# A seven-stage audio tower kernel: TensorE's visits in another order, small splits and norm statistics on GpSimd

### What does this kernel compute?

```python
def cross_attn(xcat):                       # called for (origin, emap) and (origin, lbp)
    xn = layernorm(xcat) * ln_g + ln_b
    x1, x2 = jnp.split(xn, 2, axis=0)
    q, k, v = x1 @ Wq.T + bq, x2 @ Wk.T + bk, x2 @ Wv.T + bv      # 8 heads of 8 features
    attn = softmax(einsum('bhid,bhjd->bhij', q, k) * dim ** -0.5)
    return merge_heads(einsum('bhij,bhjd->bhid', attn, v)) @ Wo.T + bo
h = out_oe + out_ol
# second attention, one head of 64 features, masked where q[:,:,0] or k[:,:,0] is 0
h = h + attn(layernorm(h))
# one expert of 32 per row, chosen by argmax of the router; expert: 64 -> 16 -> 64
idx = argmax(xf @ router_w.T + router_b)
h = h + relu(relu(xf @ W1[idx] + b1[idx]) @ W2[idx] + b2[idx])    # xf = layernorm(h)
```

### What was edited?

On TensorE the eight half visits of the value product (`pv`, line 386) become four whole ones, in slots 2, 6, 8 and 12. The transposes of the shift rows of side 0 move from slot 11 to slot 8, behind the value product there. The second attention's `o2` product moves ahead of the first expert layer in slot 10, and the second expert layer goes from slot 13 to slot 14, its transpose from 14 to 15. The four operations that split the maxima move from VectorE to GpSimd, and so do the mean and the variance of the three norms; there the sum of squares plus 64 eps is used without division, and the factor 8 (`ROOT_D`) is put back when ScalarE copies the transposed rows. ScalarE's order follows TensorE's.

```diff
@@ tensor
-            def pv(g, kt, c, k):
+            def pv(g, c, k):
...
+                for kt in range(R):
+                    for j in range(4):
...
                     if slot == 2 and on("D"):
-                        pv(3, 0, d, kd)
+                        pv(3, d, kd)
...
-                    if slot == 3 and on("D"):
-                        pv(3, 1, d, kd)
...
-                    if slot in (6, 7) and on("C"):
-                        pv(0, slot - 6, c, kc)
+                    if slot in (6, 8, 12) and on("C"):
+                        pv((6, 8, 12).index(slot), c, kc)
...
+                    if slot == 8 and on("B"):
+                        wait(pe, sh_low[0], b + 1)
+                        if on("C"):
+                            wait(pe, shT_taken[1], c + 1)
+                        if on("D"):
+                            wait(pe, onT_taken, d + 1)
+                        shift_turn(0)
...
-                    if slot in (9, 11) and on("C"):
-                        pv(1, (slot - 9) // 2, c, kc)
                     if slot == 9 and on("D"):
                         wait(pe, onT_taken, d + 1)
+                        if on("B"):
+                            wait(pe, shT_taken[0], b + 1)
...
                     if slot == 10:
+                        if on("E"):
+                            wait(pe, p2T_taken, e + 1)
+                            ... o2 product ...
                         if on("F"):
                             wait(pe, ohT_taken, f + 1)
                             expert_in(0)
-                        if on("E"):
-                            ... o2 product ...
                     if slot == 11:
...
-                        if on("B"):
-                            wait(pe, sh_low[0], b + 1)
...
-                            shift_turn(0)
...
-                    if slot in (13, 15) and on("C"):
-                        pv(2, (slot - 13) // 2, c, kc)
-                    if slot == 13 and on("F"):
+                    if slot == 14 and on("F"):
                         wait(pe, relu_done[1], f + 1)
...
@@ scalar
-                        act.copy(x3_rows[0:D], m0[0:D, 0:NT]).then_inc(x3T_taken, 1)
+                        act.activation(x3_rows[0:D], m0[0:D, 0:NT], ACT.Copy, scale=ROOT_D).then_inc(x3T_taken, 1)
...
+                    if slot == 8 and on("B"):
+                        shift_take(0, b)
...
-                    if slot == 11 and on("B"):
-                        shift_take(0, b)
@@ vector
             def max_pair(u, b):
...
+                if pair == 0:
+                    wait(dve, sh_rest1[side], b)
...
-            def norm_mean, norm_var, split_high, split_rest, split_mid, split_low and their calls
@@ gpsimd
             def norm_center(ln, src, xc, sq, st, groups, b):
+                pool.wait_ge(ln["summed"], b + 1)
+                pool.tensor_tensor(st[:, 1], st[:, 0], minus_mean[:].to_broadcast([P, groups]),
+                                   ALU.mult).then_inc(ln["mean"], 1)
...
             def norm_scale(ln, xc, xn, st, groups, b, read):
+                pool.wait_ge(ln["sumsq"], b + 1)
+                pool.tensor_tensor(st[:, 3], st[:, 2], eps_sum[:].to_broadcast([P, groups]),
+                                   ALU.add).then_inc(ln["var"], 1)
...
+            def shift_split(side, b):
+                nm = neg_max[:, side].rearrange("p r (m g) -> p r m g", g=PAIRS)
+                rest = sh_rest[:, side].rearrange("p r (m g) -> p r m g", g=PAIRS)
+                high, mid, low = [sh_parts[:, side, :, :, i, :] for i in range(3)]
+                whole = one[:].unsqueeze(2).unsqueeze(3).to_broadcast([P, R, 2, PAIRS])
+                pool.wait_ge(max_done[PAIRS - 1], unit_count(side * HEADS + HEADS - 1, b))
+                wait(pool, shT_ready[side], b)
+                pool.tensor_tensor(high, nm, whole, ALU.mult).then_inc(sh_high[side], 1)
+                pool.wait_ge(sh_high[side], b + 1)
+                pool.tensor_tensor(rest, nm, high, ALU.subtract).then_inc(sh_rest1[side], 1)
+                pool.wait_ge(sh_rest1[side], b + 1)
+                pool.tensor_tensor(mid, rest, whole, ALU.mult).then_inc(sh_mid[side], 1)
+                pool.wait_ge(sh_mid[side], b + 1)
+                pool.tensor_tensor(low, rest, mid, ALU.subtract).then_inc(sh_low[side], 1)
             def iteration(t, k, live):
+                if on("C"):
+                    shift_split(1, c)
...
                 if on("N"):
                     norm_center(ln1, x_in[:], xc1, sq1, st1, 3 * R, n)
                     norm_scale(ln1, xc1, xn1, st1, 3 * R, n, xT_q_ready)
+                if on("B"):
+                    shift_split(0, b)
```

More of the change, by code:

```diff
@@ L48 @@
 SCALE = 0.125
+ROOT_D = 8.0
 SHIFT = 48
@@ L111, in audio_tower_kernel @@
         minus_half = sb("minus_half", [P, 1])
+        minus_mean = sb("minus_mean", [P, 1])
+        eps_sum = sb("eps_sum", [P, 1])
+        one = sb("one", [P, 1])
+        gain8 = sb("gain8", [D, 1])
         rank_sb = sb("rank_sb", [P, EXPERTS])
@@ L349, in _ @@
             pe.wait_ge(consts_loaded, 16 * N_CONST_DMAS)
-            pe.wait_ge(rows_set, 5 + 2 * BUFS)
-            pe.wait_ge(zeros_set, 2 + BUFS)
+            pe.wait_ge(rows_set, 6 + 2 * BUFS)
+            pe.wait_ge(zeros_set, 5 + BUFS)
             pe.wait_ge(id16_ready, 1)
@@ L384, in exp_pair @@
                 last.then_inc(exp_scores[pair], 1)
-            def pv(g, kt, c, k):
+            def pv(g, c, k):
                 side, half = g // 2, g % 2
-                if kt == 0:
-                    wait(pe, exp_done[(4 * g + 3) % HEADS // 2], unit_count(4 * g + 3, c))
-                if kt == 0 and g == 0:
+                wait(pe, exp_done[(4 * g + 3) % HEADS // 2], unit_count(4 * g + 3, c))
+                if g == 0:
                     wait(pe, v_taken, c + 1)
                     wait(pe, o_taken, c)
[L395 to L402, removed]
+                for kt in range(R):
+                    for j in range(4):
+                        head = 4 * half + j
+                        last = pe.matmul(o_bank[32 * j:32 * j + 32, side * NT:(side + 1) * NT],
+                                         v_aug[k][:, side * R + kt, head, :], probs[:, head, kt, :],
+                                         start=(half == 0 and kt == 0), stop=(half == 1 and kt == R - 1),
+                                         skip_group_check=True)
+                last.then_inc(pv_done[g], 1)
             def transpose_tiles(dst, src, n):
@@ L532, in iteration @@
                     if slot == 10:
-                        if on("F"):
-                            wait(pe, ohT_taken, f + 1)
-                            expert_in(0)
                         if on("E"):
@@ L542, in iteration @@
                             last.then_inc(o2_ready, 1)
+                        if on("F"):
+                            wait(pe, ohT_taken, f + 1)
+                            expert_in(0)
                     if slot == 11:
@@ L587, in iteration @@
                         transpose_tiles(m2, xn1[:, 0:R, :], R).then_inc(xT_q_ready, 1)
-                    if slot == 14 and on("F"):
-                        wait(pe, outT_taken, f + 1)
-                        pe.transpose(m0[0:P, 0:R * D], outT[:], id32[:]).then_inc(out_ready, 1)
                     if slot == 15 and on("D"):
@@ L597, in iteration @@
                         transpose_tiles(m1, xn2, R).then_inc(x2T_ready, 1)
+                    if slot == 15 and on("F"):
+                        wait(pe, outT_taken, f + 1)
+                        pe.transpose(m0[0:P, 0:R * D], outT[:], id32[:]).then_inc(out_ready, 1)
             def shift_turn(side):
@@ L626, in _ @@
             act.wait_ge(consts_loaded, 16 * N_CONST_DMAS)
-            act.wait_ge(rows_set, 5 + 2 * BUFS)
-            act.wait_ge(zeros_set, 2 + BUFS)
+            act.wait_ge(rows_set, 6 + 2 * BUFS)
+            act.wait_ge(zeros_set, 5 + BUFS)
             act.wait_ge(a2_ready, 1)
@@ L704, in iteration @@
                     if slot == 10:
-                        if on("F"):
-                            expert_relu(0, f)
                         if on("E"):
@@ L710, in iteration @@
                             act.copy(o2T[:], m2[:, 0:NT]).then_inc(o2_taken, 1)
-                    if slot == 11 and on("B"):
-                        shift_take(0, b)
+                        if on("F"):
+                            expert_relu(0, f)
                     if slot == 12 and on("F"):
@@ L719, in iteration @@
                         act.activation(x1T[0:D, 1:3].rearrange("p s c -> p (s c)"), m1[0:D, 0:2 * NT], ACT.Identity,
-                                       bias=gb_sb[:, 1:2], scale=gb_sb[:, 0:1]).then_inc(xT_kv_taken, 1)
-                    if slot == 13 and on("F"):
+                                       bias=gb_sb[:, 1:2], scale=gain8[:]).then_inc(xT_kv_taken, 1)
+                    if slot == 14 and on("F"):
                         wait(act, outT_ready, f + 1)
```

(39 more changed lines are left out.)

### What did one profiled run look like?

The page is one execution under the profiler, slowest core; times in us unless marked ns, Lnnn a source line. Parts: engine busy times, 40 slices in busy tenths (PEclk is TensorE's granted clock), DMA queues, the critical chain, the costliest instruction groups (busy, mean ns, idle before and its releaser), DMA issues.

```text
span 1513.0 us, 42029 instructions
## 1 busy us (share of the span) xinstructions
PE 1448.8 (96%) x14274; PEld 904.3 (60%) x14274; DVE 1164.3 (77%) x3285; ACT 1037.9 (69%) x1986; POOL 575.6 (38%) x900
## 2 busy tenths in 40 slices
PE   2789999999999999999999999999999999999996
PEld 1345666666666666666666666666666666666554
DVE  2667877887888788778878887887788788878742
ACT  1256777777777777777777777777777777777752
POOL 2223344434433443444344334444443443344121
PEclk9977999999999999999999999999999999999995
DMA  2212212212221222122112212221221122122100
GB/s 57 59 41 51 54 46 59 58 46 52 60 56 47 54 60 52 46 58 58 47 50 60 56 46 54 60 52 47 57 59 47 48 60 57 46 54 56 30 6 6
DMA packets 108041, 76.05 MB, mean 50 GB/s; under 512 B 56389, under 2 KB 107846, under 8 KB 108010
## 3 DMA queue, kind: packets, MB, share of 16 engines
q1 hardware_dynamic: 108010, 75.65, 20.2%
HBM read 51.52 MB, written 24.06 MB: 50 GB/s over the span
## 4 chain that ended last, share of the span: by engine, by line
issue 65%; POOL 29%; PE 2%; DMA 1%; DVE 1%; SPq 1%; POOLq 1%; ACT 0%
POOL st L1035 11%; POOL xc L1026 7%; POOL sq L1030 7%; POOL xn L1039 3%; POOL h1b L1054 1%; DMA shift_parts<-sh_rows 0%; POOLq L243 0%; PE o_bank L397 0%; POOL z_parts L1047 0%; DVE neg_max L793 0%; SPq L308 0%; PE m L618 0%; DMA k_stack<-shift_rows 0%; PE max_bank L366 0%; PE exp_bank L381 0%
## 5 line engine op out<-in xcount | busy, mean ns | idle before, releaser
L793 DVE TENSOR_REDUCE neg_max<-max_bank 125x4 f32<-125x1000 f32 x512 | 612.1, 1196 | 120.9 <-PE max_bank L366 120.6
L639 ACT ACTIVATE probs<-exp_bank 125x1000 f32<-125x1000 f32 x512 | 514.4, 1005 | 112.5 <-PE exp_bank L381 104.4
L1035 POOL TENSOR_TENSOR st<-st,minus_half 125x2 f32<-125x2 f32 (+1 forms) x192 | 175.7, 915 | 481.6 <-DVE st L788 481.6
L397 PE MATMUL o_bank<-probs,v_aug 125*32 125x250 f32 x4096 | 330.8, 392 | 0.0
L381 PE MATMUL exp_bank<-q_stack,k_stack 51*125 51x250 bf16 (+1 forms) x2048 | 223.0, 297 | 9.4 <-DMA q_stack<-shift_parts 8.4
L366 PE MATMUL max_bank<-k_stack,q_stack 48*125 48x250 bf16 x2048 | 200.4, 274 | 12.4 <-DVE neg_max L793 8.1
L1047 POOL TENSOR_TENSOR z_parts<-z_rest,z_parts 128x500 bf16<-128x500 f32 x64 | 68.3, 1067 | 333.0 <-DVE z_parts L853 333.0
L381 PEld LDWEIGHTS exp_bank<-q_stack,k_stack 51*125 51x125 bf16 (+1 forms) x2048 | 98.9, 133 | 129.8 <-issue 96.8
L618 PE MATMUL m<-x_rows,w_sb 128*128 128x250 f32 x512 | 146.5, 410 | 1.5 <-ACT x_rows L699 0.8
L366 PEld LDWEIGHTS max_bank<-k_stack,q_stack 48*125 48x125 bf16 x2048 | 125.7, 137 | 17.7 <-DVE neg_max L793 12.6
L397 PEld LDWEIGHTS o_bank<-probs,v_aug 125*32 125x32 f32 x4096 | 85.8, 109 | 73.3 <-issue 49.7
(11 more groups left out here) (104 smaller groups left out, 2463.0 us busy)
## 6 DMA issues: line engine op xcount, KB each, us to landing
x_in<-x SPq DMA_DIRECT2D x64, 187.5 KB
k_parts<-z_parts SPq DMA_DIRECT2D x128, 93.8 KB, 2.6
k_stack<-k_parts SPq DMA_DIRECT2D x128, 93.8 KB
k_stack<-k_parts SPq DMA_DIRECT2D x128, 62.5 KB
q_parts<-z_parts SPq DMA_DIRECT2D x64, 93.8 KB, 2.3
q_stack<-q_parts SPq DMA_DIRECT2D x128, 46.9 KB
q_stack<-shift_parts SPq DMA_DIRECT2D x256, 5.9 KB
q_stack<-q_parts SPq DMA_DIRECT2D x128, 31.2 KB
```

What stands on the lines that cost most here:

```text
L397: last = pe.matmul(o_bank[32 * j:32 * j + 32, side * NT:(side + 1) * NT], v_aug[k][:, side * R + kt, head, :], probs[:, head, kt, :], star ...
L639: act.activation(probs[:, head:head + 2].rearrange("p h k q -> p h (k q)"), exp_bank[0:P, :, 0:R * NT], ACT.Exp, scale=SCALE).then_inc(exp ...
L793: dve.tensor_reduce(neg_max[:, side].rearrange("p r (m g) -> p m r g", g=PAIRS)[:, :, :, pair], max_bank[0:P, :, 0:R * NT].rearrange("p m ...
L1035: pool.tensor_tensor(st[:, 4], st[:, 3], minus_half[:].to_broadcast([P, groups]), ALU.pow).then_inc(ln["rstd"], 1)
```

### How long did it take before?

| | before |
|---|---|
| time, median of 3 runs | 1520.5 us (1519.97 to 1529.94) |
| the profiled execution: its own time / its span | 1514.83 us / 1513.0 us |
| TensorE (PE) busy | 1448.8 us, 96% |
| VectorE (DVE) busy | 1164.3 us, 77% |
| ScalarE (ACT) busy | 1037.9 us, 69% |
| GpSimd (POOL) busy | 575.6 us, 38% |
| mean granted TensorE clock | 0.976 |

### What happened to the run time?

Slower: a run takes 19.2% more time than it did.

The changed kernel takes 1808.84 us (median of 4 runs, 1803.86 to 1818.86) against 1520.24 us before (median of 4 runs): ratio 1.192, 95% interval 1.186 to 1.198. It is slower by 289 us.

A forecast was written before the change was run, and what follows sets the result against it. TensorE, always busy at full clock in the steady part, was taken as the bound: +2.9 us wait less 0.4 us for joins gives +2.5 us in each of about 62 iterations, +155 us: 1675 us, range 1585 to 1740.

The forecast's parts named there:

- TensorE sets the time: 300 to 700 us: TensorE always busy at full clock, 21.87 us per iteration; VectorE, ScalarE and GpSimd have room.
- The wait: Slot 8, shift rows of side 0: TensorE arrives near 712.8, rows ready near 715.7, about 2.9 us waiting per iteration.
- The joined value products: Four value-product visits joined to four others on TensorE: each join saves 0.1 us, 0.4 us per iteration.
- The clock: TensorE's granted clock, full in the steady part, is left as it is.
- The other side: GpSimd reaches the splits before TensorE needs them; only the joins count, 1493 us; chance of over 1% faster 0.12.

### Why was the prediction right about the wait and wrong about the time?

The main cause of the 289 us lies in one place: TensorE, which had been busy without a gap and sets the time of this kernel, waits 2.95 us in each iteration for a small result of GpSimd, and because of that idle stretch its clock is then halved for some 7 us. The result is the four splits of the score maxima (high, rest, mid, low); TensorE transposes them to the shift rows, which the change moved from slot 11 to slot 8. Moving the four splits ahead of the norm's scaling in GpSimd's queue, with nothing else touched, brought the changed kernel from 1808.8 to 1478.4 us, below the kernel before. Moving the shift rows back to slot 11 alone gave 1480.5 us. The loss thus needs both, the early rows and the late splits.

**TensorE sets the time: right.** The prediction started from full business at full clock in the steady part. The work that left VectorE bought nothing that shows: VectorE's busy time fell by 90 us while the kernel became slower.

**The wait: right, in place and size.** The prediction put TensorE's arrival at the shift rows of side 0 against the chain sum of squares, variance, power, scaling, four splits, took 0.2 us for each small operation and 0.08 us between two, and forecast 2.9 us per iteration. Measured: 2.95 us (179.7 us over 61 iterations), with 0.20 to 0.22 us for the small operations. A little luck is in the match. The terms of the chain add up to 3.7 us, not to the 3.9 that the prediction wrote, and 3.66 us were measured (920.57 to 924.23); the sum of squares was allowed to end 0.2 us earlier and did not (it ended 0.52 us behind the start of the slot's scores, 0.44 before). The two slips cancel: 712.0 less 0.2 plus 3.9 gives the 715.7 that the prediction wrote, and so does 712.0 plus 3.7.

**The joined value products: right in kind, about half of what TensorE saved.** Estimated were 0.1 us per join, 0.4 us per iteration. Two half visits took 2 x 0.56 = 1.12 us, a whole one takes 0.98 us (917.57 to 918.55), so 0.14 us per join and 0.56 us per iteration. With the splits moved ahead, TensorE's busy time per iteration fell from 21.88 to 21.05 us, by 0.83 us; the iteration shortened by 0.55 us only, because 0.28 us of it is now idle time. The joins explain 0.56 us of the 0.83. Part of the rest shows in the pieces that no longer stand directly behind a half visit: the last projection of the second attention took 0.58 us to the next start behind one (716.46 to 717.04) and 0.48 us without (912.89 to 913.37, with the splits moved ahead). The joins and the new order were not run alone on the kernel before, so this division is argued from durations, not shown.

**The clock: the step that failed.** The prediction said "the granted clock, full in the steady part, I leave as it is." It took from the profile a clock that belonged to a TensorE without gaps, forecast a gap of 2.9 us in every iteration, and did not ask whether that clock would survive the gap. It did not: the clock fell to 0.50 about 1 us behind such a wait. The term for the clock was thus put at nothing without a reason. With the splits as late as before but 2.35 us of TensorE's idle time filled by useless matmuls, the clock stayed at 1.00, and the kernel took 1637.0 us instead of 1808.8. So about 172 us of the loss, 3.0 us per iteration, are the price of the clock (the two times come from different sessions, in which the kernel before took 1520 and 1525 us). The remaining 159 us between that kernel and the 1478.4 us without the wait are the price of the waiting itself, for which the prediction had 2.9 us in 62 iterations, 180 us. The predicted 1675 us is thus 38 us above the kernel that waits without a fall of the clock; the waiting counted for less in the whole time, and the saving on TensorE for more.

The terms as measured, per iteration: 21.33 us with the splits moved ahead, 2.95 us of wait, and what is left to 27.09 us is 2.8 us for the clock. That agrees with the 2.86 us by which the stretch from the shift rows to slot 12's value product takes longer at the low clock (7.48 against 4.62 us). The Trainium skill (TensorE: Matmul & The Clock Gate, Part 1, "What's actually happening") lists two states of TensorE's clock, half and full, and says that the throttled one is the default and that activity releases it. The trace agrees on the two states and on the role of activity: continuous work behind the fall reads 0.50 first and 1.00 later, and the filled wait kept 1.00.

**The other side** that the prediction named, the splits ready before TensorE needs them, did not come by the ways it gave (shorter spans on GpSimd, an earlier sum of squares). Another order on GpSimd brings it about: 1478 us measured, against the 1493 us predicted for it. (From its own terms, 1520 us less 0.4 us in 62 iterations, that figure should be about 1495 us.)

### What carries over to other kernels?

When work goes to an engine with much idle time, look at its place in that engine's queue, not at its busy share: GpSimd was 42% busy and had been idle for 4 us shortly before it made TensorE wait, because the short urgent work stood behind an operation that waited for another engine. Put what the limiting engine needs next ahead of what it needs later. And when a change would open a gap in a TensorE that was never idle, ask whether the clock will stay full, and price both answers: here 2.9 us of waiting cost nearly 6 us per iteration, while a gap of 0.54 us left the clock full. What lies between the two was not measured.

### What did the runs show of the hardware that was not expected?

The clock did not fall during the 2.9 us of idle time but about 1 us after the work had resumed (window 924.28 to 925.80: 0.87, which is full speed for some 1.1 us of the 1.52 and half for the rest; then 0.50). It stayed at half through more than 6 us in which TensorE was busy all the time (898.2 to 904.9: busy 6.70 of 6.70 us, clock 0.50).

At half clock both kinds of matmul slowed by nearly the same factor. From start to start, the float32 expert layer took 1.83 us (928.03 to 929.86) against 0.95 us at full clock (905.98 to 906.93), and the bf16 `exp_bank` scores took 0.47 us (925.98 to 926.45) against 0.26 (907.45 to 907.71). The recorded durations, 2.04 against 1.11 and 0.68 against 0.43 us, reach into the next piece and make the short one look less affected.

A gap of 0.54 us, left over when useless matmuls filled the rest of the wait, left the clock at 1.00.
